# Layer 2 of a two-layer graph transformer: another order of squares, adjacency adds and the last group's scores

### Which function is being tuned?

```python
# layer 2 (12 heads of 32), x: (128, 64, 384), adj: (128, 64, 64), all float32
q, k, v = x @ Wq.T, x @ Wk.T, x @ Wv.T + bv            # split into 12 heads
scores = q @ k.T * 384**-0.5 + (adj + adj)              # per graph and head
p = softmax(scores)                                     # all-zero rows give 0
out = (p @ v) @ Wo.T + bo
x = layernorm(x + out)                                  # mean and variance over 384
```

### What was edited?

There are three edits in layer 2. In the looped steps ScalarE takes the squares of group g-2 behind the copies of P^T of group g-1 (and behind the high part of the next x^T) instead of ahead of them; in steps 32 and 33, behind the high part of ctx. VectorE does both adjacency adds ahead of the first low part of ctx. Step 31, the one with the last group in front, gets lists of its own on all three engines: TensorE does the scores behind V's first tile and then V's second, waits for the adds, and only then turns P of group 30; ScalarE and VectorE follow that order.

```diff
--- before.py
+++ after.py
@@ -1509,14 +1509,19 @@
                 b = g - 1
                 if front:
                     values(g, 0)
+                if front and not more:
+                    pe.wait_ge(y_done, TILES * b)
+                    scores(g, back)
+                    values(g, 1)
+                    pe.wait_ge(biased, TILES * (g + 1))
                 if back:
                     for t in range(TILES):
                         turn_p(b, t)
-                if front:
+                if front and more:
                     values(g, 1)
                 if back:
                     wait_for_pv(b)
-                if front:
+                if front and more:
                     scores(g, back)
                 if back:
                     for t in range(TILES):
@@ -1594,17 +1599,32 @@
 
             def step(g, front=True, back=True, late=True, more=True):
                 b = g - 1
-                if late:
+                if front and not more:
                     for t in range(TILES):
                         square(g - 2, t)
+                    norm(g - 2)
+                    for t in range(TILES):
+                        take_pt(b, t)
+                    for t in range(TILES):
+                        exp(g, t)
+                        ctxt_high(b, t)
+                    for t in range(TILES):
+                        keep_v(g, t)
+                    return
                 if back:
                     for t in range(TILES):
                         take_pt(b, t)
                 if front and more:
                     xt_high(g + 1)
+                if front and late:
+                    for t in range(TILES):
+                        square(g - 2, t)
                 if back:
                     for r in range(2):
                         ctxt_high(b, r)
+                if late and not front:
+                    for t in range(TILES):
+                        square(g - 2, t)
                 if front:
                     for t in range(TILES):
                         keep_v(g, t)
@@ -1707,16 +1727,32 @@
 
             def step(g, front=True, back=True, late=True, more=True):
                 b = g - 1
+                if front and not more:
+                    take_v(g, 0)
+                    for t in range(TILES):
+                        add_adj(g, t)
+                    for t in range(TILES):
+                        find_max(g, t)
+                    find_magnitude(g, 0)
+                    take_v(g, 1)
+                    invert_sum(g, 0)
+                    for r in range(2):
+                        ctxt_low(b, r)
+                    find_magnitude(g, 1)
+                    invert_sum(g, 1)
+                    finish(b)
+                    return
                 if front:
                     for t in range(TILES):
                         take_v(g, t)
                 if front and more:
                     xt_low(g + 1)
+                if front:
+                    for t in range(TILES):
+                        add_adj(g, t)
                 if back:
                     ctxt_low(b, 0)
                 if front:
-                    for t in range(TILES):
-                        add_adj(g, t)
                     for t in range(TILES):
                         find_max(g, t)
                 if back:
```

### What did one profiled run look like?

How to read it: one execution, slowest core, us unless ns; L and a number is a source line. 1 busy time by engine, 2 the same in 40 slices (tenths; PEclk the granted TensorE clock), 3 DMA queues, 4 the chain that set the end, 5 groups by cost and what they waited for, 6 DMA issues and landing times.

```text
span 1972.0 us, 58076 instructions
## 1 busy us (share of the span) xinstructions
PE 1870.0 (95%) x22160; PEld 1830.5 (93%) x22160; DVE 1291.8 (66%) x2507; ACT 1081.0 (55%) x2366; POOL 496.2 (25%) x616
## 2 busy tenths in 40 slices
PE   7699999999999999999999999988799999999996
PEld 6599999999999999999999999988789999999995
DVE  5566666666666666666666666654577777777775
ACT  4365455654556545655556555544456656565654
POOL 0111122121221112121131211211333344433343
PEclk8899999999999999999999999999899999999998
DMA  7534444444444444444444444334322233222231
GB/s 184 150 105 113 126 119 113 127 109 128 116 119 120 112 129 115 124 118 109 135 109 123 117 113 132 99 98 106 84 80 71 84 88 88 80 81 76 85 88 59
DMA packets 268682, 213.42 MB, mean 108 GB/s; under 512 B 142816, under 2 KB 251104, under 8 KB 268640
## 3 DMA queue, kind: packets, MB, share of 16 engines
q1 hardware_dynamic: 268640, 212.85, 39.6%
HBM read 120.33 MB, written 79.69 MB: 101 GB/s over the span
## 4 chain that ended last, share of the span: by engine, by line
PE 83%; ACT 5%; DVE 4%; DMA 3%; SPq 3%; issue 2%; POOL 0%; ACTq 0%; DVEq 0%; POOLq 0%
PE a_bank L446 29%; PE a_banks L446 28%; PE b_bank L1423 12%; PE b_banks L1423 5%; PE a_bank L495 2%; ACT b_pt L1567 2%; PE b_banks L1461 2%; PE b_bank L1488 2%; PE a_banks L515 2%; SPq L262 1%; PE b_banks L1469 1%; ACT b_unused L1580 1%; DMA a_work<-x_turned 1%; DMA x_turned<-a_work 0%; DMA a_work<-ctx_turned 0%
## 5 line engine op out<-in xcount | busy, mean ns | idle before, releaser
L446 PE MATMUL a_bank<-a_x1t_hi,a_w_hi 128*128 128x256 f32 x1152 | 328.2, 285 | 20.1 <-DVE a_x1t_lo L917 20.1
L446 PE MATMUL a_bank<-a_x1t_hi,a_w_lo 128*128 128x256 f32 x1152 | 324.7, 282 | 0.0
L446 PE MATMUL a_bank<-a_x1t_lo,a_w_hi 128*128 128x256 f32 x1152 | 324.6, 282 | 0.0
L734 ACT ACTIVATE a_work<-a_bank,a_b 128x256 f32<-128x256 f32 x384 | 160.2, 468 | 203.4 <-PE a_bank L446 202.9
L446 PE MATMUL a_banks<-a_w_hi,a_hid_hi 128*128 128x384 f32 x768 | 258.8, 337 | 0.6 <-DVE a_hid_lo L932 0.6
L446 PE MATMUL a_banks<-a_w_hi,a_hid_lo 128*128 128x384 f32 x768 | 258.2, 336 | 0.0
L446 PE MATMUL a_banks<-a_w_lo,a_hid_hi 128*128 128x384 f32 x768 | 258.2, 336 | 0.0
L932 DVE TENSOR_TENSOR a_hid_lo<-a_work,a_hid_hi 128x512 fp32r<-128x512 f32 x192 | 131.6, 698 | 191.1 <-ACT a_hid_hi L739 191.1
L446 PEld LDWEIGHTS a_bank<-a_x1t_hi,a_w_hi 128*128 128x128 f32 x1152 | 221.0, 192 | 22.9 <-DVE a_x1t_lo L917 21.0
L446 PEld LDWEIGHTS a_bank<-a_x1t_lo,a_w_hi 128*128 128x128 f32 x1152 | 221.6, 192 | 0.0
L446 PEld LDWEIGHTS a_bank<-a_x1t_hi,a_w_lo 128*128 128x128 f32 x1152 | 220.5, 191 | 0.0
(11 more groups left out here) (172 smaller groups left out, 5615.2 us busy)
## 6 DMA issues: line engine op xcount, KB each, us to landing
a_work<-in_x SPq DMA_DIRECT2D x64, 384.0 KB, 3.3
p_turned<-a_work SPq DMA_DIRECT2D x256, 64.0 KB, 2.3
a_work<-p_turned SPq DMA_DIRECT2D x32, 512.0 KB, 3.3
xt_raw<-in_xT SPq DMA_DIRECT2D x32, 384.0 KB, 3.9
ctx_turned<-a_work SPq DMA_DIRECT2D x256, 48.0 KB, 1.7
a_work<-ctx_turned SPq DMA_DIRECT2D x32, 384.0 KB, 3.5
x_turned<-a_work SPq DMA_DIRECT2D x256, 48.0 KB, 1.7
a_work<-x_turned SPq DMA_DIRECT2D x32, 384.0 KB, 3.8
```

The costliest lines, as they stand in the source:

```text
L446: r = pe.matmul(out, lhs[a], rhs[b], start=first and n == 0, stop=last and n == 2)
L734: r = act.activation(silu[:, p % 2, s * GROUP:(s + 1) * GROUP], A[p % 3][:, s * GROUP:(s + 1) * GROUP], ACT.Silu, bias=b1[:, m:m + 1])
```

### How long did it take before?

| | us |
|---|---|
| time, median of 3 runs | 1971.73 (1971.13 to 1973.51) |
| profiled execution, its own time | 1973.86 |
| its span in the trace | 1972.0 |
| TensorE busy | 1870.0 (95%) |
| VectorE busy | 1291.8 (66%) |
| ScalarE busy | 1081.0 (55%) |
| GpSimd busy | 496.2 (25%) |
| TensorE busy in 1600 to 1700 us (layer 2) | 95.65 of 100 |
| the same, 1000 to 1100 us (layer 1) | 100.00 of 100 |
| TensorE busy in 1950 to 1972 us | 9.48 of 22 |

### What happened to the run time?

The edit saved 1.6% of the run time.

| | us |
|---|---|
| time after, median of 4 runs | 1941.39 (1940.79 to 1941.95) |
| time before, beside it, median of 4 runs | 1972.47 (1971.13 to 1973.51) |
| ratio after to before | 0.9843, 95% interval 0.9826 to 0.986 |
| profiled execution after, its own time | 1941.22 |
| its span in the trace | 1939.4 |

The change saves 31.1 us, 1.6%. That is faster as forecast, but by more: the forecast was 1948 us, and its range ended at 1943.

The account below looks back on a forecast made before the run. The prediction took TensorE to set the pace in layer 2. From 1971.7 us it took 20.3 off for the loop and 3.5 off the end, giving 1948 us, 8 times in 10 between 1943 and 1956.

Parts of the forecast that it names:

- The copies of P^T hold up the scores: Layer 2 steps: scores waited 13.8 us in 19 steps for ScalarE's copies of P^T, queued behind the square of group g-2.
- The squares fit into ScalarE's wait ahead of ctx's high part: Looped steps, ScalarE: squares of 1.2 us fit into a wait of 2.2 us a step.
- 0.7 us off each of 29 steps, 20 us: Layer 2 loop: scores following V at once saves 0.7 us in each of 29 looped steps, 20 us.
- the forecast had TensorE idle once: Layer 2 step of about 17.4 us: TensorE sets the pace and is idle once in it.
- A rest of 0.1 to 0.2 us a step may stay: Looped steps: six semaphore waits stand ahead of the scores and may still cost 0.1 to 0.2 us a step.
- ctx's low part ends 4.4 us behind the start of the scores: Looped steps: with VectorE's adds ahead, ctx's low part ends about 4.4 us after scores start; TensorE wants it at 6.9.
- VectorE's adds in front only give slack: Looped steps, VectorE: adds move ahead of ctx's low part, nothing new waits, and the softmax chain gets slack.
- 3.5 us off the end: Last groups: scores ahead of the transposes let adds and last P^T copies begin earlier, estimated at 3.5 us.
- 5.9 forecast: Last groups: the adds begin at about 1936 and not 1941.91.
- 4.2 forecast: Last groups: the last copies of P^T begin near 1949.5 and not 1953.75.
- The strongest way to slower: Scores' gap is the waits' issue time, so the loop gives nothing; with costlier last groups 1976 us; slower: 0.03.
- Its other half: Last groups' new order, with its serial bias wait ahead of the transposes, costs 4 us instead of saving; slower: 0.03.

### Why the forecast had the direction right and the size wrong

The main cause: in each of the 29 looped steps of layer 2, TensorE stood still ahead of the scores, because ScalarE's copies of P^T came late. They stood in ScalarE's list behind squares that waited for the mean from VectorE. The change ends this, and a smaller stop inside the transposes with it, and those 29 steps fall from 507.6 to 482.3 us. That is 25.2 of the 31.1 us. Some 22 of the 25 are the wait for the copies: with nothing but the squares moved behind the copies, the 29 steps took 22.3 us less.

Point by point:

- *The copies of P^T hold up the scores, as ScalarE takes them behind the squares.* Right. With nothing but the squares moved behind the copies, the kernel took 1947.6 us (1972.1 before, ratio 0.9875), and the wait was gone from the trace.
- *The squares fit into ScalarE's wait ahead of ctx's high part.* Right: of that wait's 2.2 us a step, 0.3 are left.
- *0.7 us off each of 29 steps, 20 us.* This is the step that failed: the term was mis-sized. It measured 0.87 us a step over the 29, 25.2 us in all, and 0.90 (17.45 to 16.55) from the third step on. With 25.2 us in its place the forecast's own sum gives 1943.0 us, the end of its range; the other 1.6 us down to 1941.4 lie within the scatter told below. Two things were missed.
  - The 0.7 us was read from the idle time that the view of waits gives (13.8 us in 19 steps). That idle time is counted from the end of V's last matmul. In the trace each V matmul lasts 0.34 us, while the next one starts 0.17 us after it. What TensorE loses is the distance from start to start less what that distance is without a wait: 1.04 to 1.09 us before and 0.27 after, so 0.8 us. The Trainium skill (Perfetto Trace Analysis, section Tensor Engine Instruction (MATMUL, LD_WEIGHTS)) says that the profiler estimates a TensorE end instead of observing it. Records of 0.34 us that start every 0.17 us fit with that.
  - TensorE was held a second time in each step, for 0.11 us inside the transposes of P (1.34 against 1.23 us up to V's second tile), with no idle time in any row, since the records overlap there; the forecast had TensorE idle once. The transposes of the second tile waited for GpSimd's scaling of that tile: it ended 0.58 us into the twelve transposes, and the seventh started 0.13 us behind it. With ScalarE's squares moved alone this stays, and the step takes 16.67 us. With VectorE's adds moved alone the scaling ends 0.57 us ahead of the transposes, these take 1.47 us instead of 1.58, and the step takes 16.55.
- *A rest of 0.1 to 0.2 us a step may stay for the six semaphore waits ahead of the scores.* Right, at its lower end: the scores start 0.27 us behind V's last matmul, 0.10 more than the 0.17 us from one V matmul to the next. The 0.8 us above are already counted without it. Whether the six waits make this 0.10 us, no run shows.
- *ctx's low part ends 4.4 us behind the start of the scores, TensorE wants it at 6.9, so nothing new waits.* Right: it ended 4.3 us behind (1713.25 - 1708.92), and in 1600 to 1700 us TensorE is busy 100.00 of 100 us.
- *VectorE's adds in front only give slack.* Too little said. With that edit alone, the squares left ahead of the copies, the kernel took 1945.3 us (ratio 0.9865): as much as the move on ScalarE, or more. VectorE's chain from the scores to the mean takes 13.0 us instead of 14.2, so the squares are over in time and the copies start 0.95 us behind the transposes' start, the same as with the other edit (1.92 before). The two edits cure one wait, and they do not add: 22.3 and 25.7 us in the steps alone, 25.4 together.
- *3.5 us off the end, from the scores of the last group ahead of the transposes.* The size is nearly right: 3.0 us, and 2.7 in a second profiled execution. The source was taken too narrowly. With the last steps' edit alone the end was 2.5 us shorter, and 1969.1 us in all (ratio 0.9982, interval to 0.9993); but with both loop orders and the old last steps it was 2.0 us shorter already, so on top of those the new last steps bring only 0.7 to 1.0. Against the scores of group 30, the last group's adds began 6.3 us earlier (5.9 forecast) and its copies of P^T only 2.9 (4.2 forecast). The forecast had TensorE idle some 3 us ahead of group 30's output projection, perhaps at a lower clock: it waited 3.2 us, and the projection's 18 matmuls then took 5.84 us, against 3.12 in a looped step. The granted clock in 1914.7 to 1921 us was 0.57, near the lower level of 1.2 GHz. The kernel before had 5.9 us of idle time ahead of that projection and a granted clock of 0.67 over it.
- *The strongest way to slower, the gap being the waits' own issue time.* Refuted: the gap left with either order edit, and all six waits are still there. Its other half, new last steps that cost 4 us, is refuted by the run with those alone, which was 3.0 us faster.

The steps and the end make 28.2 us. The rest of the 31.1, about 3 us, lies within the scatter of code that the change leaves alone: the part of the kernel ahead of the scores of step 1 took 1407.4 to 1413.2 us in seven profiled executions, in no order that follows the edits, and 1408.8 and 1411.3 us in two executions of the same changed kernel. The one profiled execution of the kernel before had the longest such part. The medians allow an estimate: less the steps and the end as profiled, 1413.2 us are left for the kernel before (its median of 13 runs), 1413.3 with VectorE's order alone, 1410.8 and 1411.8 for the whole change in its two sets of runs. So a share of 1 or 2 us for the change here is neither shown nor excluded. Against 1971.6 us in a second set of runs, the change took 1942.3, 29.3 us less. By the starts of the same VectorE instruction in the seven traces, 3.2 us of the spread are there at 190 us, it stays near 3.0 up to 1250 us, and the rest comes between there and the scores of step 1. What makes either part vary was not tried and stays open.

### What carries over to other kernels?

When a list in order puts work with slack (here squares that wait for a mean) ahead of work that feeds the bottleneck engine, either move it back or make its input earlier; count the gain once, since both remove the same wait. Size a stop on TensorE from start to start against the same pair of matmuls without a wait, not from the idle time printed beside it, and look for stops inside overlapping records too. Before an edit to the last steps is given a gain of its own, ask what the loop's edits already do there. Keep the forecast's range at least as wide as the scatter of the part that the change doesn't touch.

### What did the runs show of the hardware that I had not expected?

- The first pass of the loop has a stop inside the P V matmuls that no later pass shows: 1.44 us before, 1.97 and 1.29 us in the two profiled executions of the whole change, and between these in the other four. The profile names no releaser. The row from the whole change:

```profile
1429.35 0.46 PE L1488 MATMUL b_bank<-b_pt,b_v_rows 64*32 64x64 f32 x25 [1.97 <-issue]
```

- In every looped step, the first small operation behind the residual sum on VectorE, `b_nmean` (128x2 elements), ended 0.02 to 0.03 us behind GpSimd's scaling of P. Before: 0.47 us from 1707.61, ending at 1708.08, with GpSimd's 1.47 us from 1706.59 ending at 1708.06. After: 0.21 us from 1705.19, ending at 1705.40, with GpSimd's ending at 1705.38. For the last group, where GpSimd has no scaling under way, it took 0.17 us in all seven profiled executions. A looped step and the last group, both of the kernel before:

```profile
1707.61 0.47 DVE L1702 TENSOR_SCALAR b_nmean<-b_ysum 128x2 f32<-128x2 f32 x1
...
1964.92 0.17 DVE L1702 TENSOR_SCALAR b_nmean<-b_ysum 128x2 f32<-128x2 f32 x1
```

So this operation seems to be held until GpSimd's is over. That is read from the traces; no run took GpSimd's work out of the loop. If it is so, the wait made the mean, and with it the squares, 0.3 us later in the kernel before (an estimate, 0.47 - 0.17).
